# Rank products by high and low parts, and the last tile in three pieces

## The chip, the cores and the metric

The kernel runs on one core of a Trainium2 chip. The metric is the device time of one execution in microseconds, median of the runs. Some parts of the argument rest on one profiled execution, whose own time is given beside them.

## What is computed

`x` holds 64 batches of 64 channels by 1024 columns. Each batch is first mixed over its channels with a 64 x 64 matrix of its own (eight matrices, weighted by a softmax of a small network on `cond`), then multiplied by a 1024 x 1024 weight with a bias, plus a low-rank term (rank 16) whose adapter is chosen by the batch's number; the result is added to `x`.

```python
agg_w = einsum('bk,koi->boi', att, weight); agg_b = att @ bias_k
h = einsum('boi,bih->boh', agg_w, x) + agg_b[:, :, None]
y = einsum('bsd,od->bso', h, W) + bias
lo = einsum('bsr,bor->bso', einsum('bsd,brd->bsr', h, A[adapter]), B[adapter])
out = x + y + where(use_lora, lo, 0)
```

## The kernel before, in words

Two batches make a tile of 128 rows; there are 32 tiles and 16 pairs of tiles. The kernel turns the order round: it multiplies `x` with the weight first (`W` and the three `A` together, 1072 columns) and mixes the channels after. Every fp32 operand is split into a high part, rounded to the reduced-precision type fp32r, and a low part, the difference; a product is then three fp32r matmuls (high x high, high x low, low x high). Pairs 0 and 1 are plain products. From pair 2 (`PLAIN_PAIRS`) to pair 15 (`LAST`) a pair is made by seven products of quarter blocks, P1, P2, P6, P7, P5, P3, P4 in this order, whose sums VectorE forms (`make_c11`, `make_u2`, ... `make_c21`). A product has two parts of 268 columns, each 12 matmuls (`product`, L1267). Pair 2 and pair 15 have bodies of their own, pairs 3 to 14 run in a loop (`all_pairs`).

Mixing a pair lags behind its product. `mix_z(q, i, h)` (L1306, L1313) multiplies the block-diagonal mixing matrix `blk` of tile i of pair q with `z`, the parts of the product, in halves of 512 columns, and adds the rank term from `t_parts`. `mix_p(q, i)` (L1285) makes the mixed rank columns: `p_sel` (128 x 96, made by `p_chain` on VectorE from the product's last 48 columns) times `blk_f`, in fp32. ScalarE (`t_high`, L699) and VectorE (`t_low`, L965) split the result into `t_parts`. VectorE adds x to each half (`add_x`, L976), and SyncE stores it. Each engine works through a list written by hand, and semaphores order them: `x.wait_ge(sem, n)` holds an engine up, and with it all that it has behind.

In the loop, TensorE runs for pair q: P1; `mix_p(q-1, 1)`, `mix_p(q-1, 0)`; P2; `mix_z(q-1, 0, 0)`; P6; `mix_z(q-1, 0, 1)`; P7; `mix_z(q-1, 1, 0)`; P5, P3, P4; `mix_z(q-1, 1, 1)`. VectorE runs at the pair's start: z of 21, `left_low` of A22, z of 22, `blk_low(q-1, 1)` (L959), `t_low` twice; and after P3: `make_c12`, `p_12`, `make_c21` part 0, `left_low` of A12, `make_c21` part 1, z of 12, `left_low` of S2, `left_sum` of S4, `add_x(q-1, 1, 1)`. ScalarE makes the high parts ahead of each. SyncE loads x for the next pair after the low part of A22 is there (`load_raw`), and reloads `blk_f`, the rank rows and the x to be added as their readers finish.

Pair 15 ends with P4 in two parts, the two `mix_p(15, i)` about them, and then four `mix_z`, those of tile 31 in the place of the product group (`group_x`) after a wait for the last quarter's low parts (`last_lo_ready`); its x lies in `xo[:, 1]`, loaded by `reload_x(LAST, 1)`. The last halves are added and stored one by one (L592).

Of the kernel before, what the change touches and what calls it, by code (L numbers as in the profile page):

```python
# [7 lines left out]
HID = 1024  # L8
# [4 lines left out]
P = 128  # L13
# [4 lines left out]
LR = NLORA * RANK  # L18
# [72 lines left out]
def adaln_ffn(nc, x, x_t, cond_pack, b2, mixw, bias_k, wa, up_b, b_rows, w_rows, a_rows, starts, consts, out):  # L91
# [14 lines left out]
    with ctx:  # L106
# [73 lines left out]
        b_cols = sb("b_cols", [P, WN, LR])  # L180
# [145 lines left out]
        p_ready = [sem(f"p_ready{i}") for i in range(2)]  # L326
        t_mixed = sem("t_mixed")
# [40 lines left out]

        def blk_by(q, i):

            return q * 2 + (i + 1)

        def half_by(q, i, h):

            return q * 4 + (2 * i + h + 1)

# [16 lines left out]
        def _(sp):  # L393
# [177 lines left out]
            def body(q):  # L571
                if is_pair(q, PLAIN_PAIRS):
                    reload_x(1, 1)
                else:
                    store(q - 2, 1)
                    if not is_pair(q, LAST):

                        sp.wait_ge(xs_lo_ready["A22"], split_by(q))
                        load_raw(q + 1)
                    reload_x(q - 1, 1)  # L580
                    refill(q - 1, 1)
                if not is_pair(q, LAST):
                    sp.wait_ge(xs_lo_ready["S4"], split_by(q))
                    load_raw12(q + 1)
                first_tile(q)

            all_pairs(sp, body)
            reload_x(LAST, 1)
            for i in range(2):
                for h in range(NH):  # L590
                    sp.wait_ge(half_added, half_by(LAST, i, h))
                    sp.dma_start(out[TILES - 2 + i][:, HALVES[h]], xo[:, i, HALVES[h]]).then_inc(stored[i], 16)  # L592
            for i in range(2):
                sp.wait_ge(stored[i], 16 * (LAST + NH))
# [26 lines left out]
        def _(act):  # L621
# [196 lines left out]
            def body(q):  # L818
                more = not is_pair(q, LAST)
                z21_high(q - 1)  # L820
# [3 lines left out]
                blk_high(q - 1, 1)  # L824
# [28 lines left out]
        def _(dve):  # L853
# [102 lines left out]

            def blk_low(q, i):
# [15 lines left out]
            def add_x(q, i, h, result=None):  # L973
                dve.wait_ge(x_in[i], (q + 1) * 16)
                dve.wait_ge(half_done, half_by(q, i, h))
                dve.tensor_tensor(xo[:, i, HALVES[h]], out_ps[h][:] if result is None else result, xo[:, i, HALVES[h]],  # L976
                                  ALU.add).then_inc(half_added, 1)
# [137 lines left out]
            def body(q):  # L1115
                more = not is_pair(q, LAST)
                if is_pair(q, PLAIN_PAIRS):
# [66 lines left out]
                if more:  # L1184
                    make_c21(q, 0)
                    left_low(q + 1, "A12")
                    make_c21(q, 1)
                    z_low(q, "12", u[:, 0, :, :])
                    left_low(q + 1, "S2")
                    left_sum(q + 1, "S4")  # L1190
                    add_x(q - 1, 1, 1)
                else:
# [15 lines left out]
        def _(pe):  # L1208
# [66 lines left out]

            def mix_p(q, i):
# [10 lines left out]
            def mix_z(q, i, h):  # L1287
                very_last = is_pair(q, LAST) and i == 1
                if h == 0:
                    pe.wait_ge(blk_lo_ready, blk_by(q, i))  # L1290
                    if very_last:
                        pe.wait_ge(last_lo_ready, NPART)
                    else:
                        pe.wait_ge(z_lo_ready["11" if i == 0 else "21"], q + 1)
                else:
                    pe.wait_ge(z_lo_ready["12" if i == 0 else "22"], q + 1)
                if very_last:

                    result = group_x[:, h, :]
                    pe.wait_ge(c12_made, q)  # L1300
                else:
                    result = out_ps[h][:]
                    if not (is_pair(q, 0) and i == 0):
                        pe.wait_ge(half_added, half_by(q, i, h) - 2)
# [8 lines left out]
                pe.matmul(result, t_parts[0:UP_ROWS, i, :], b_sel[0:UP_ROWS, i, HALVES[h]],  # L1313
                          start=False, stop=True).then_inc(half_done, 1)
# [57 lines left out]
            def body(q):  # L1372
# [19 lines left out]
                for i in (1, 0):  # L1392
                    mix_p(q - 1, i)
# [14 lines left out]
                mix_p(q, 0)  # L1408
                product(q, "P4", 1)
                for i in range(2):  # L1410
                    for h in range(NH):
                        mix_z(q, i, h)
# [56 lines left out]
```

## Time and profile before

| | |
|---|---|
| time, median of 3 runs | 426.42 us (425.97 to 426.63) |
| the profiled execution | 426.37 us |
| its span, first to last instruction | 424.5 us |
| busy: TensorE / its weight loads | 99% / 96% |
| busy: VectorE / ScalarE / GpSimd | 75% / 38% / 1% |
| DMA | 76.69 MB, mean 181 GB/s |
| granted TensorE clock | 0.999 of 2.4 GHz |

Busy is the share of the span in which an engine has an instruction in work. TensorE's matmuls overlap, and so do its weight loads; what one costs is read from the distance between starts, not from its length. The same holds for VectorE, whose next operation starts before the one before has ended. Operations of a queue (TensorE's sequencer, SyncE) stand under the engine's name with a q.

### The profile page before, as it was taken

Reading aid. Unit: us, or ns where it says so; the run is one execution under the profiler, and the core shown is the slowest. Engines: PE = TensorE matmul, PEld = TensorE weight load, DVE = VectorE, ACT = ScalarE, POOL = GpSimd, SP = SyncE. Lnnn points to the kernel's source line nnn. Section 1 sums busy time; section 2 is a strip of 40 time slices with the busy share of each in tenths; the row PEclk is TensorE's granted clock in tenths of the full one; section 3 lists DMA queues with packets and bytes.
Section 4 is the critical chain, followed back from the end, with each engine's and each line's share of the span. In section 5 each row is a group of like instructions: output and inputs, shape, how many; then the busy total and the mean of one; then the engine's idle time right before and its main releaser. Section 6 shows DMA issues by size and latency. Waiting matters only on the chain.

```text
span 424.5 us, 9786 instructions
## 1 busy us (share of the span) xinstructions
PE 420.1 (99%) x3176; PEld 406.0 (96%) x3176; DVE 318.9 (75%) x607; ACT 159.8 (38%) x305; POOL 4.0 (1%) x16
## 2 busy tenths in 40 slices
PE   9999999999999999999999999999999999999996
PEld 9999998999999999999999999999999999999995
DVE  3698967987776868767696776869677685967666
ACT  4778883342331414233141422414132241413311
POOL 2001000000000000000000000000000000000000
PEclk9999999999999999999999999999999999999999
DMA  7997846848464363845536374563637546364455
GB/s 259 315 307 170 294 138 220 269 141 240 145 186 147 118 206 108 238 144 173 160 110 196 125 239 143 160 173 109 188 134 221 160 137 187 111 191 138 145 177 203
DMA packets 37504, 76.69 MB, mean 181 GB/s; under 512 B 14808, under 2 KB 17020, under 8 KB 37488
## 3 DMA queue, kind: packets, MB, share of 16 engines
q1 hardware_dynamic: 37200, 75.93, 57.8%
q10 hardware_dynamic: 288, 0.55, 0.4%
q8 instruction: 9, 0.15, 0.2%
q14 instruction: 7, 0.06, 0.0%
HBM read 57.69 MB, written 18.77 MB: 180 GB/s over the span
## 4 chain that ended last, share of the span: by engine, by line
PE 99%; DVE 0%; issue 0%; DVEq 0%
PE group_a L1267 39%; PE group_x L1267 29%; PE out_ps L1306 10%; PE group_x L1240 6%; PE group_a L1240 6%; PE out_ps L1313 3%; PE spare_ps L1211 2%; PE t_ps L1285 1%; PE spare_ps L1285 1%; PE spare_ps L1330 0%; PE out_ps L1330 0%; PE group_x L1306 0%; DVE xo L976 0%; PE group_x L1313 0%; PE t_ps L1319 0%; PE out_ps L1365 0%
## 5 line engine op out<-in xcount | busy, mean ns | idle before, releaser
L1267 PE MATMUL group_a<-wa_hi,xs 128*128 128x268 f32 x896 | 175.7, 287 | 0.0
L1267 PEld LDWEIGHTS group_a<-wa_hi,xs 128*128 128x128 f32 x896 | 143.4, 188 | 1.8
L1267 PE MATMUL group_x<-wa_hi,xs 128*128 128x268 f32 x672 | 132.4, 287 | 0.0
L1267 PE MATMUL group_a<-wa_lo,xs 128*128 128x268 f32 x448 | 128.2, 286 | 0.0
L1267 PEld LDWEIGHTS group_x<-wa_hi,xs 128*128 128x128 f32 x672 | 107.5, 188 | 0.7
L648 ACT ACTIVATE xs<-raw 128x512 fp32r<-128x512 f32 x84 | 52.5, 626 | 121.9 <-PE group_x L1267 80.9
L1267 PE MATMUL group_x<-wa_lo,xs 128*128 128x268 f32 x336 | 96.2, 286 | 0.0
L1267 PEld LDWEIGHTS group_a<-wa_lo,xs 128*128 128x128 f32 x448 | 84.5, 189 | 1.7
L656 ACT ACTIVATE z_hi<-u 128x536 fp32r<-128x536 f32 x44 | 28.6, 653 | 94.7 <-PE out_ps L1313 83.0
L1267 PEld LDWEIGHTS group_x<-wa_lo,xs 128*128 128x128 f32 x336 | 63.3, 188 | 0.7
L901 DVE TENSOR_TENSOR xs<-raw,xs 128x512 fp32r<-128x512 f32 x84 | 57.7, 688 | 2.2 <-ACT xs L648 2.1
L976 DVE TENSOR_TENSOR xo<-out_ps,xo 128x512 f32<-128x512 f32 x62 | 42.3, 686 | 4.5 <-PE out_ps L1313 3.6
L942 DVE TENSOR_TENSOR z_lo<-u,z_hi 128x536 fp32r<-128x536 f32 x44 | 31.2, 710 | 0.0
L924 DVE TENSOR_TENSOR u<-group_a,u 128x536 f32<-128x536 f32 x14 | 10.0, 717 | 25.5 <-PE group_a L1267 25.5
L1240 PE MATMUL group_x<-wa_hi,xs 128*128 128x268 f32 x144 | 25.8, 292 | 0.0
L1240 PE MATMUL group_a<-wa_hi,xs 128*128 128x268 f32 x144 | 25.3, 288 | 0.0
L1306 PE MATMUL out_ps<-z_hi,blk_hi 128*128 128x512 f32 x62 | 24.6, 396 | 0.0
L1306 PE MATMUL out_ps<-z_lo,blk_hi 128*128 128x512 f32 x62 | 24.5, 395 | 0.0
L1306 PE MATMUL out_ps<-z_hi,blk_lo 128*128 128x512 f32 x62 | 24.5, 395 | 0.0
L1313 PE MATMUL out_ps<-b_sel,t_parts 104*128 104x512 f32 x62 | 24.5, 395 | 0.0
L919 DVE TENSOR_TENSOR u<-group_x,u 128x536 f32<-128x536 f32 x14 | 10.0, 717 | 17.9 <-PE group_x L1267 17.9
L1240 PEld LDWEIGHTS group_x<-wa_hi,xs 128*128 128x128 f32 x144 | 21.4, 188 | 0.4 <-issue 0.2
(141 smaller groups left out, 464.8 us busy)
## 6 DMA issues: line engine op xcount, KB each, us to landing
xo<-in_x SPq DMA_DIRECT2D x32, 512.0 KB, 4.1
out<-xo SPq DMA_DIRECT2D x30, 512.0 KB, 2.7
b_sel<-up_scratch SPq DMA_DIRECT2D x64, 192.0 KB
raw<-in_x_t SPq DMA_DIRECT2D x36, 256.0 KB, 4.4
raw<-in_x_t SPq DMA_DIRECT2D x14, 512.0 KB, 5.4
wn_sb<-in_w_rows SPq DMA_DIRECT2D x8, 512.0 KB, 7.5
w_raw<-in_wa SPq DMA_DIRECT2D x6, 536.0 KB, 9.7
mix_scratch<-mix SPq DMA_DIRECT2D x1, 1024.0 KB, 6.4
```

The source lines that it names most:

```text
L648: act.activation(xs[:, PLACE[name], 0, :], left_raw(name), ACT.Copy).then_inc(xs_hi_ready[name], 1)
L656: act.activation(quad(z_hi, name), source, ACT.Copy).then_inc(z_hi_ready[name], 1)
L901: dve.tensor_tensor(xs[:, place, 1, :], left_raw(name), xs[:, place, 0, :].bitcast(F32), ALU.subtract).then_inc(xs_lo_ready[name], 1)
L919: dve.tensor_tensor(u[:, 2, :, :], acc_x, u[:, 0, :, :], ALU.add).then_inc(u3_made, 1)
L924: dve.tensor_tensor(u[:, 0, :, :], acc_a, u[:, 0, :, :], ALU.add).then_inc(u4_made, 1)
L942: dve.tensor_tensor(quad(z_lo, name), source, quad(z_hi, name).bitcast(F32), ALU.subtract).then_inc(z_lo_ready[name], 1)
L976: dve.tensor_tensor(xo[:, i, HALVES[h]], out_ps[h][:] if result is None else result, xo[:, i, HALVES[h]], ALU.add).then_inc(half_added, 1)
L1211: pe.matmul(spare_ps[:, 0:P], idle[:], idle[:], start=True, stop=True)
L1240: mm = pe.matmul(group[:, part, 0:PART], xs[:, place, x_part, own], w_part[:, c, cols], start=(j == 0 and c == 0 and k == 0), stop=(j == 1 ...
L1267: mm = pe.matmul(group[:, part, 0:PART], xs[:, place, x_part, own], w_part[:, c, cols], start=(c == 0 and k == 0), stop=(c == HK - 1 and k ...
L1306: pe.matmul(result, blk[:, i, :], z[:, i, HALVES[h]], start=k == 0, stop=False)
L1313: pe.matmul(result, t_parts[0:UP_ROWS, i, :], b_sel[0:UP_ROWS, i, HALVES[h]], start=False, stop=True).then_inc(half_done, 1)
```

## The change

Two things change.

The rank products of pairs 2 to 14 (`mix_p_split`) are made by parts: `p_sel` is split into `p_hi` (ScalarE, `p_high`) and `p_lo` (VectorE, `p_low`), and with the `blk_hi` and `blk_lo` that the mixing needs anyway three fp32r matmuls take the place of one in fp32. So `blk` of tile 1 has to be split before the rank product: `blk_high(q-1, 1)` and `blk_low(q-1, 1)` move to the front of a pair's work on ScalarE and VectorE. The new tiles take the place of `b_cols`, which is done with by then. Pairs 0, 1 and 15 keep the fp32 product.

The very last tile is made in three pieces: columns 536 to 1024, 0 to 268 and 268 to 536. The first needs only the quarter 22 and goes between the parts of P4, the second goes after P4 and ahead of tile 30, the third after tile 30. Its x is fetched into `raw[:, 1]` in pair 15's body, once A22's low part is made, and the result is added there and stored from there.

```diff
+        b_place = slab("b_slab", WN * LR * 4)
+        p_hi = at("p_hi", [P, 2, MISC], b_place, F32R)
+        p_lo = at("p_lo", [P, 2, MISC], b_place + 2 * MISC * 4, F32R)
+        last_pieces = [(slice(HC, HID), group_x[:, 0, 0:HID - HC]),
+                       (slice(0, PART), group_x[:, 1, 0:PART]),
+                       (slice(PART, HC), t_ps[:, 0:PART])]
+        END = [("last", 0), ("last", 1), ("half", 0), ("half", 1), ("last", 2)]
 # SyncE, body(q)
                     sp.wait_ge(xs_lo_ready["S4"], split_by(q))
                     load_raw12(q + 1)
+                else:
+                    sp.wait_ge(xs_lo_ready["A22"], split_by(LAST))
+                    sp.dma_start(raw[:, 1, :], x[TILES - 1]).then_inc(raw_in, 16)
                 first_tile(q)
-            reload_x(LAST, 1)
-            for i in range(2): ... the four halves
+            for n in range(2):
+                store_last(n)
+            for h in range(NH): ... the two halves of tile 30
+            store_last(2)
 # ScalarE
+            def p_high(q, i):
+                act.wait_ge(p_ready[i], q + 1)
+                if is_pair(q, PLAIN_PAIRS):
+                    act.wait_ge(b_red_ready, 1)
+                else:
+                    act.wait_ge(t_mixed, tile_by(q - 1, i))
+                act.activation(p_hi[:, i, :], p_sel[:, i, :], ACT.Copy).then_inc(p_hi_ready, 1)
             def body(q):
+                if not is_pair(q, PLAIN_PAIRS):
+                    blk_high(q - 1, 1)
                 z21_high(q - 1)
...
                 z22_high(q - 1)
-                blk_high(q - 1, 1)
+                if is_pair(q, PLAIN_PAIRS):
+                    blk_high(1, 1)
...
                     blk_high(q, 0)
+                    p_high(q, 1)
                     left_high(q + 1, "A12", (q, "P3"))
                     z12_high(q)
+                    p_high(q, 0)
                     left_high(q + 1, "S2", (q, "P6"))
 # VectorE
+            def p_low(q, i):
+                dve.wait_ge(p_hi_ready, p_by(q, i))
+                dve.tensor_tensor(p_lo[:, i, :], p_sel[:, i, :], p_hi[:, i, :].bitcast(F32), ALU.subtract).then_inc(p_lo_ready, 1)
+            def add_last(n):
+                cols, result = last_pieces[n]
+                dve.wait_ge(raw_in, split_by(LAST) * 32 + 16)
+                dve.wait_ge(half_done, end_by("last", n))
+                dve.tensor_tensor(raw[:, 1, cols], result, raw[:, 1, cols], ALU.add).then_inc(half_added, 1)
             def body(q):
+                blk_low(q - 1, 1)
                 z_low(q - 1, "21", u[:, 2, :, :])
                 left_low(q, "A22")
                 z_low(q - 1, "22", c22_raw[:])
-                blk_low(q - 1, 1)
...
                     make_c21(q, 0)
+                    p_low(q, 1)
                     left_low(q + 1, "A12")
                     make_c21(q, 1)
                     z_low(q, "12", u[:, 0, :, :])
+                    p_low(q, 0)
                     left_low(q + 1, "S2")
...
                     z21_low_last(0)
+                    add_last(0)
                     make_c21(q, 1)
                     z21_low_last(1)
+                    add_last(1)
                     for h in range(NH):
                         add_x(q, 0, h)
-                    for h in range(NH):
-                        add_x(q, 1, h, group_x[:, h, :])
+                    add_last(2)
 # TensorE
+            def mix_p_split(q, i):
+                pe.wait_ge(p_lo_ready, p_by(q, i))
+                pe.wait_ge(blk_lo_ready, blk_by(q, i))
+                pe.wait_ge(t_lo_ready, tile_by(q - 1, i))
+                for k, (p_part, blk) in enumerate(((p_hi, blk_hi), (p_hi, blk_lo), (p_lo, blk_hi))):
+                    mm = pe.matmul(tile_ps[i][0:MISC, 0:P], p_part[:, i, :], blk[:, i, :], start=k == 0, stop=k == 2)
+                mm.then_inc(t_mixed, 1)
+            def mix_last(n): ... waits, and four matmuls as in mix_z, on last_pieces[n]
                 for i in (1, 0):
-                    mix_p(q - 1, i)
+                    mix_p_split(q - 1, i)
                 products(q, "P2")
...
                 mix_p(q, 0)
+                mix_last(0)
                 product(q, "P4", 1)
-                for i in range(2):
-                    for h in range(NH):
-                        mix_z(q, i, h)
+                mix_last(1)
+                for h in range(NH):
+                    mix_z(q, 0, h)
+                mix_last(2)
```

## Rows read from the trace of the kernel before

**Rows 1.** The page, chain that ended last: shares of the span by engine.

```profile
PE 99%; DVE 0%; issue 0%; DVEq 0%
```

**Rows 2.** Busy time by stretch, one steady pair: each engine's busy us and instructions.

```profile
119.95:144.90 24.95, 24.95 (x191) 24.23 (x190) 18.77 (x39) 7.93 (x16) 0.00 (x0) 1.00 0.54 162
```

**Rows 3.** Line 1285, the fp32 rank products: ns min/median/max, first and last start.

```profile
L1285 PEld LDWEIGHTS t_ps<-blk_f,p_sel x32: 159/163/163, 47.0 to 415.3; 128*96 128x96 f32 x32
```

**Rows 4.** Timeline, TensorE's weight loads about a pair's rank products: start, us.

```profile
119.95 0.29 PEld L1285 LDWEIGHTS spare_ps<-blk_f,p_sel 128*96 128x96 f32 x2
120.18 0.27 PEld L1285 LDWEIGHTS t_ps<-blk_f,p_sel 128*96 128x96 f32 x2
120.40 0.19 PEld L1267 LDWEIGHTS group_x<-wa_hi,xs 128*128 128x128 f32 x1
120.51 0.19 PEld L1267 LDWEIGHTS group_x<-wa_lo,xs 128*128 128x128 f32 x1
120.64 0.19 PEld L1267 LDWEIGHTS group_x<-wa_hi,xs 128*128 128x128 f32 x1
```

**Rows 5.** Timeline, weight loads: the last rank product, reached by an idle TensorE.

```profile
415.25 0.24 PEld L1285 LDWEIGHTS t_ps<-blk_f,p_sel 128*96 128x96 f32 x2
```

**Rows 6.** Lines 1283, 1284 (117 to 121 us) and 1300: TensorE's sequencer.

```profile
L1283 PEldq FUSED_REGOPS  x1: 37/37/37, 117.9 to 117.9; - x1
...
L1284 PEldq FUSED_REGOPS  x1: 51/51/51, 118.0 to 118.0; - x1
...
L1300 PEldq EVENT_SEMAPHORE  x2: 51/1215/2379, 416.7 to 419.3; - x2
```

**Rows 7.** Timeline, VectorE through a pair boundary: start, us, idle before.

```profile
110.45 0.72 DVE L924 TENSOR_TENSOR u<-group_a,u 128x536 f32<-128x536 f32 x1 [1.94 <-PE group_a L1267]
...
112.45 0.26 DVE L952 TENSOR_TENSOR p_sel<-p_sum,const_all 128x96 f32<-128x96 f32 x1
112.62 0.69 DVE L901 TENSOR_TENSOR xs<-raw,xs 128x512 fp32r<-128x512 f32 x1
...
119.27 0.71 DVE L942 TENSOR_TENSOR z_lo<-u,z_hi 128x536 fp32r<-128x536 f32 x1
...
121.12 0.29 DVE L959 TENSOR_TENSOR blk_lo<-blk_f,blk_hi 128x128 fp32r<-128x128 f32 x1
```

**Rows 8.** Timeline, ScalarE at the same boundary.

```profile
115.33 0.62 ACT L648 ACTIVATE xs<-raw 128x512 fp32r<-128x512 f32 x1
117.31 0.65 ACT L656 ACTIVATE z_hi<-u 128x536 fp32r<-128x536 f32 x1 [1.36 <-PE out_ps L1313]
```

**Rows 9.** Timeline, VectorE in the last 9 us.

```profile
415.77 0.34 DVE L965 SCALAR_TENSOR_TENSOR t_parts<-t_parts,const_all,spare_ps 96x128 fp32r<-96x128 f32 x1
...
417.66 0.43 DVE L938 TENSOR_TENSOR u<-group_a,u 128x268 f32<-128x268 f32 x1
418.59 0.44 DVE L970 TENSOR_TENSOR z_lo<-u,z_hi 128x268 fp32r<-128x268 f32 x1 [0.50 <-ACT z_hi L687]
418.94 1.28 DVE L976 TENSOR_TENSOR xo<-out_ps,xo 128x512 f32<-128x512 f32 x2
...
421.33 0.69 DVE L976 TENSOR_TENSOR xo<-group_x,xo 128x512 f32<-128x512 f32 x1 [0.24 <-PE group_x L1313]
```

**Rows 10.** Timeline, TensorE's matmuls in the last 8 us.

```profile
418.67 0.39 PE L1313 MATMUL out_ps<-b_sel,t_parts 104*128 104x512 f32 x1
...
419.44 0.39 PE L1306 MATMUL group_x<-z_lo,blk_hi 128*128 128x512 f32 x1
```

**Rows 11.** Line 592, the last four stores: the issue's ns, first and last start.

```profile
L592 SPq DMA_DIRECT2D out<-xo x4: 332/338/344, 419.7 to 422.1; - x4
...
DMA to landing us min/median/max: 2.0/2.0/2.1
```

**Rows 12.** Timeline, SyncE: the block loads of pair 15.

```profile
400.51 2.43 SPq L414 DMA_DIRECT2D blk_f<-mix_scratch x4
```

More of the change, by code:

```diff
@@ L367, in tile_by, with p_by @@
             return q * 2 + (2 - i)
+        def p_by(q, i):
+            return q * 2 + (2 - i - 2 * PLAIN_PAIRS)
         def blk_by(q, i):
@@ L584, in body, with store_last @@
                     load_raw12(q + 1)
+                else:
+                    sp.wait_ge(xs_lo_ready["A22"], split_by(LAST))
+                    sp.dma_start(raw[:, 1, :], x[TILES - 1]).then_inc(raw_in, 16)
                 first_tile(q)
             all_pairs(sp, body)
-            reload_x(LAST, 1)
-            for i in range(2):
-                for h in range(NH):
[L591 to L594, printed above, removed]
+            def store_last(n):
+                sp.wait_ge(half_added, end_by("last", n))
+                cols, _ = last_pieces[n]
+                sp.dma_start(out[TILES - 1][:, cols], raw[:, 1, cols]).then_inc(stored[1], 16)
+            for n in range(2):
+                store_last(n)
+            for h in range(NH):
+                sp.wait_ge(half_added, end_by("half", h))
+                sp.dma_start(out[TILES - 2][:, HALVES[h]], xo[:, 0, HALVES[h]]).then_inc(stored[0], 16)
+            store_last(2)
+            sp.wait_ge(stored[0], 16 * (LAST + NH))
+            sp.wait_ge(stored[1], 16 * (LAST + len(last_pieces)))
         @block.gpsimd
@@ L971, in z21_low_last, with add_x @@
                                   ALU.subtract).then_inc(last_lo_ready, 1)
-            def add_x(q, i, h, result=None):
+            def add_x(q, i, h):
                 dve.wait_ge(x_in[i], (q + 1) * 16)
-                dve.wait_ge(half_done, half_by(q, i, h))
-                dve.tensor_tensor(xo[:, i, HALVES[h]], out_ps[h][:] if result is None else result, xo[:, i, HALVES[h]],
-                                  ALU.add).then_inc(half_added, 1)
+                dve.wait_ge(half_done, end_by("half", h) if is_pair(q, LAST) else half_by(q, i, h))
+                dve.tensor_tensor(xo[:, i, HALVES[h]], out_ps[h][:], xo[:, i, HALVES[h]], ALU.add).then_inc(half_added, 1)
+            def add_last(n):
[3 more added lines that the diff above has]
+                dve.tensor_tensor(raw[:, 1, cols], result, raw[:, 1, cols], ALU.add).then_inc(half_added, 1)
             def make_masks():
@@ L1185, in body @@
                     make_c21(q, 0)
+                    p_low(q, 1)
                     left_low(q + 1, "A12")
@@ L1188, in body @@
                     z_low(q, "12", u[:, 0, :, :])
+                    p_low(q, 0)
                     left_low(q + 1, "S2")
@@ L1287, in mix_z @@
             def mix_z(q, i, h):
-                very_last = is_pair(q, LAST) and i == 1
                 if h == 0:
                     pe.wait_ge(blk_lo_ready, blk_by(q, i))
[L1291 to L1294, printed above, removed]
+                    pe.wait_ge(z_lo_ready["11" if i == 0 else "21"], q + 1)
                 else:
                     pe.wait_ge(z_lo_ready["12" if i == 0 else "22"], q + 1)
[L1297 to L1304, printed above, removed]
+                result = out_ps[h][:]
+                if not (is_pair(q, 0) and i == 0):
+                    pe.wait_ge(half_added, half_by(q, i, h) - 2)
                 for k, (blk, z) in enumerate(((blk_hi, z_hi), (blk_hi, z_lo), (blk_lo, z_hi))):
@@ L1313, in mix_z, with mix_last @@
                 pe.matmul(result, t_parts[0:UP_ROWS, i, :], b_sel[0:UP_ROWS, i, HALVES[h]],
+                          start=False, stop=True).then_inc(half_done, 1)
+            def mix_last(n):
+                cols, result = last_pieces[n]
+                if n == 0:
+                    pe.wait_ge(blk_lo_ready, blk_by(LAST, 1))
+                    pe.wait_ge(z_lo_ready["22"], LAST + 1)
+                    pe.wait_ge(c12_made, LAST)
+                else:
+                    pe.wait_ge(last_lo_ready, n)
+                    pe.wait_ge(t_lo_ready, tile_by(LAST, 0))
+                for k, (blk, z) in enumerate(((blk_hi, z_hi), (blk_hi, z_lo), (blk_lo, z_hi))):
+                    pe.matmul(result, blk[:, 1, :], z[:, 1, cols], start=k == 0, stop=False)
+                if n == 0:
+                    pe.wait_ge(up_in[1], (LAST + 1) * 16 * UP_DMAS)
+                    pe.wait_ge(t_lo_ready, tile_by(LAST, 1))
+                pe.matmul(result, t_parts[0:UP_ROWS, 1, :], b_sel[0:UP_ROWS, 1, cols],
                           start=False, stop=True).then_inc(half_done, 1)
@@ L1408, in body @@
                 mix_p(q, 0)
+                mix_last(0)
                 product(q, "P4", 1)
-                for i in range(2):
-                    for h in range(NH):
-                        mix_z(q, i, h)
+                mix_last(1)
+                for h in range(NH):
+                    mix_z(q, 0, h)
+                mix_last(2)
             all_pairs(pe, body)
```

6 lines of the change are left out of this document (5 added, 1 removed).

## The prediction

> **What bounds the kernel now.** I read the chain of work that ended last first: TensorE makes up 99% of it [rows 1]. The busy time by stretch then says whether the chain is held up inside the pairs: one steady pair takes 24.95 us, and TensorE is busy for 24.95 of them [rows 2] (two more pairs show the same). So a TensorE slot made shorter or longer in the middle pairs goes straight into the end, and VectorE, ScalarE and the queue of SyncE count only where they release TensorE later than it arrives. After that I read TensorE's weight loads one by one around a rank product [rows 4], VectorE's order of work through the pair boundary [rows 7], and last the end, where VectorE's last add and the last store lie behind TensorE [rows 9 to 11]. The profiled execution took 426.37 us with a span of 424.5, so 1.87 us lie around the span and stay; the median of the runs is 426.42. The sum is made against 426.37. A measurement of this kernel tells about 0.2% (0.85 us) from no change.
>
> **Rank products in the pairs 2 to 14 (13 pairs, 26 products).** Removed are 26 fp32 products, each recorded as two weight loads of 96 columns and two matmuls of 128 columns. Added are 78 reduced-precision matmuls of 128 columns, each with a weight load of its own.
> The slot now: the first load of the first product starts at 119.95, the product P2's second load at 120.51, so 0.56 us [rows 4].
> The slot then: what a short matmul costs is set by the slower of its stream and the next load. A load of 96 columns, when nothing else holds it, takes 0.08: two loads in 0.24, one of them 0.16 long [rows 3, 5]. A stream of 128 columns at the rate of the product's 268 columns in 0.13 (120.51 to 120.64, [rows 4]) is about 0.06 (estimate). So the loads decide: 0.13 to the second load, which still waits for P1's last matmul, five more steps of 0.08 to P2's first load, and 0.11 from there to its second one (120.40 to 120.51 [rows 4]): 0.65 in place of 0.56. Per pair +0.085, times 13 **+1.1 us**.
> No row shows a reduced-precision matmul of fewer than 268 columns. Ends: if streams alone counted, 0.13 + 5 x 0.06 + 0.11 = 0.54, that is -0.3 us in all; if such a short stream ran at the pace of the fp32 pass of 128 columns (0.11, the steps in [rows 4]), 0.13 + 5 x 0.11 + 0.11 = 0.79, +3.0 us. I take 0.08, since its row is a load of exactly this width.
> The trace shows a product of two passes of 0.11 here. The Trainium skill, "FP8 and Floating Point Precision", section "TensorE Precision Notes", counts true FP32 as four passes through the array, so that three single passes would be a quarter less: 0.11 of the 0.44 us that the two products hold, or -1.4 us in all, where the row on the loads gives +1.1. That rule counts streams only; it is a rival below, with the row's own numbers.
>
> **The wait that comes with it.** The fp32 product read `blk_f` and `p_sel`, both long there. The split one waits for `p_lo` and `blk_lo` of both tiles. When are they there? VectorE runs without a gap worth the name from `make_u4` at 110.45, which P5's end releases, until after this point; so its work is a fixed distance behind P5, as TensorE's is. `blk_low(q-1, 1)` moves from 121.12 to the place of the z subtraction at 119.27 [rows 7]. Two `p_low` of 96 columns are put in ahead of it; a 96-column operation holds VectorE for 0.17 (112.45 to 112.62 [rows 7]). So `blk_low` starts at 119.27 + 0.34 = 119.61 and ends 0.29 later at 119.90. TensorE's first rank load stands at 119.95 [rows 4]: the cover is 0.05 us, about a semaphore's way.
> That counts twice, because TensorE's sequencer runs ahead: it handled the waits of this product at 117.9 to 118.0, two microseconds before its load [rows 6]. Now it is stopped there until 119.9 or so, as it was for 2.38 us near the end (L1300, [rows 6]), and what is queued behind, the six small matmuls and all of P2, is then handed out in real time. The two sequencer operations of one product stand 0.1 apart [rows 6]. The new function has three waits on computed values, so I count one more operation for the first tile after the release (first load at about 120.04, its matmul 0.05 late) and two to three for the second tile (0.2 to 0.3, of which 0.16 lie under the small matmuls: 0.05 to 0.14). Ends: 0, if these waits ride in the matmul itself, and 0.25 per pair, if all operations are exposed. I take 0.12, near the row on the spacing: times 13 **+1.6 us**.
> Everything else of this part is hidden. ScalarE: `blk_high(q-1, 1)` takes z21's place at 117.31, and `p_high(q, 0)` holds up the copy of S2 at 115.33 [rows 8] until `p_12` is done, some 0.5 us; VectorE wants that copy only after its second `p_low`, over a microsecond later. VectorE's A22 subtraction moves by about 0.55 us and with it SyncE's next x load, behind which the stores and refills of the pair are queued; VectorE stood idle before `make_u4` for 1.94 us [rows 7], which takes that up. If that cover were gone, 0.5 us a pair would show.
>
> **The end.** Order now: P4 part 1, two halves of tile 30, two of tile 31. The last tile had to wait for z21: its second matmul came at 419.44, where 418.67 plus two matmuls of 512 columns (0.24 each at the rate of [rows 4]) gives 419.15; 0.3 us lost [rows 10]. Then: 488 columns of tile 31 between the parts of P4, 268 columns after, tile 30, and 268 columns last. The columns are the same, 4 x 1024 for each tile, so TensorE ends earlier by the lost 0.3 less up to 0.1, which the first piece may lose waiting for `t_low` (until 416.11 [rows 9], a few hundredths before or after its last matmul is due): -0.2. VectorE: its second `z21_low` comes after P4 part 1, which ends 0.92 later (four matmuls of 488 columns at that rate); some 0.3 of it VectorE was late by itself before, so I put it at 419.2 instead of 418.59; then an add of 268 columns (0.35 between starts, as the like row of 0.43), two of 512 (0.60 between starts) and the last of 268, 0.43 long in place of 0.69 [rows 9]: start 419.2 + 0.35 + 0.35 + 0.60 + 0.65 = 421.15, end 421.6 against 422.0. The last store takes 134 KB instead of 256. It may be held up by the store issued just before it; the landing of 2.0 us [rows 11] I take as 1.9. In all **-0.45 us**, between -0.2 (issue held up, landing as long) and -0.7.
> The early x: one more issue on SyncE's queue (0.34 [rows 11]) and 512 KB go ahead of the block loads of pair 15 at 400.51 [rows 12]; their readers stand after P7, and the load it replaces came at the queue's end. Nothing on the path. If `blk` came late, ScalarE and then `make_u3` would be held up first.
>
> **Sum.** 426.37 + 1.1 + 1.6 - 0.45 = 428.6 us, 0.5% slower than the median.
>
> **The rivals.**
> A. The waits cost nothing: they ride in the matmul, or VectorE is a tenth earlier. For it: 0.05 us of cover is there by the sum. Against: the sequencer's rows, two microseconds ahead. 426.37 + 1.1 - 0.45 = 427.0, no difference that can be measured. Chance 0.20.
> B. Faster: streams set the price, not loads. One mechanism: an fp32 product holds 0.22 us, which is four streams of 128 columns at 0.055 to 0.06, and the split one has three; 0.33 for 0.44 us per pair, -1.4 us; with the end 426.37 - 1.4 - 0.45 = 424.5. It decides where a load of 96 columns hides under a stream of 0.06. Against: the loads 0.08 apart [rows 5]. Chance 0.08.
> C. Short reduced-precision matmuls run slower than their columns. At the fp32 pass, 0.11: +3.0, and then the sequencer's operations are half hidden (+0.6): 426.37 + 3.0 + 0.6 - 0.45 = 429.5; chance 0.07. At a whole fp32 product each, 0.22: 0.13 + 6 x 0.22 = 1.45 per pair, +11.6 us, 437.5; chance 0.07. No row excludes it; the rows at 268 columns say nothing for it.
> The forecast keeps 0.58.
>
> **How the numbers follow.** The likeliest case alone, with its bounds (wait 0.05 to 0.25 a pair, end -0.2 to -0.7), is 427.4 to 430.5. The range takes in A and the first part of C: 426.7 to 430.5, which leaves out B and the second part of C, 0.15. Faster by over 0.2%: B, 0.08. Within 0.2%: A, 0.20. Slower: the forecast and C, 0.72.
>
> **What would show it.** Right: rank loads 0.08 apart, 0.65 or more from the first one to P2's second; a gap in TensorE's loads at the first rank product or between the tiles; the sequencer's operations of the new function standing just ahead of the loads instead of two microseconds; a steady pair of 25.1 to 25.2 us; the last add of 0.43 us ending some 0.4 sooner after TensorE's start of P4 than before. Wrong: loads 0.06 apart (B), matmuls 0.11 or 0.22 apart (C), a pair of 25.03 (A). An end that gained nothing would point to the store before the last one, and a pair of over 25.3 us to a wait that I have not seen, first of all the next x load.

## The result and the profile after

The changed kernel takes 429.1 us (median of 6 runs, 429.0 to 429.52) against 426.27 us (425.83 to 426.63) before: ratio 1.0067, 95% interval 1.0057 to 1.0078. It is slower by 0.7%, and the time lies 0.5 us above the forecast of 428.6. The profiled execution took 429.0 us with a span of 427.26, against 426.37 and 424.54: 2.6 us and 2.7 us more.

The chain and the steady pair of the kernel after, to be held against [rows 1, 2]. First the page's chain, by engine:

```profile
PE 98%; DVE 1%; issue 0%; DVEq 0%
```

Then the busy time by stretch, over one steady pair (window, its length, then each engine's busy us with instructions: TensorE, its loads, VectorE, ScalarE, GpSimd; granted clock, DMA share, GB/s):

```profile
120.00:145.13 25.13, 25.13 (x192) 24.39 (x191) 19.10 (x40) 8.51 (x19) 0.00 (x0) 1.00 0.53 161
```

TensorE is still the chain, and a pair takes 25.13 us in place of 24.95, at the same granted clock of 1.00. So the loss is made in the pairs. TensorE's weight loads at one pair's rank products answer [rows 4] (start, us):

```profile
145.67 0.19 PEld L1329 LDWEIGHTS group_a<-wa_hi,xs 128*128 128x128 f32 x1
145.88 0.16 PEld L1344 LDWEIGHTS spare_ps<-blk_hi,p_hi 128*96 128x96 f32 x1
145.96 0.16 PEld L1344 LDWEIGHTS spare_ps<-blk_lo,p_hi 128*96 128x96 f32 x1
146.04 0.17 PEld L1344 LDWEIGHTS spare_ps<-blk_hi,p_lo 128*96 128x96 f32 x1
146.18 0.16 PEld L1344 LDWEIGHTS t_ps<-blk_hi,p_hi 128*96 128x96 f32 x1
146.26 0.16 PEld L1344 LDWEIGHTS t_ps<-blk_lo,p_hi 128*96 128x96 f32 x1
146.34 0.17 PEld L1344 LDWEIGHTS t_ps<-blk_hi,p_lo 128*96 128x96 f32 x1
146.43 0.19 PEld L1329 LDWEIGHTS group_x<-wa_hi,xs 128*128 128x128 f32 x1
146.54 0.19 PEld L1329 LDWEIGHTS group_x<-wa_lo,xs 128*128 128x128 f32 x1
```

I call the stretch from P1's last load (145.67) to P2's second one (146.54) the junction. It is 0.87 us here and was 0.69 before. Its steps, start to start, are 209, 82, 83, 134, 81, 83, 85 and 112 ns; before they were 125, 127, 108, 109, 109 and 110. Three things are to be seen: six steps of a short load in place of four fp32 passes; 209 in place of 125 ns ahead of the first load; and 134 in place of some 83 ns between the two tiles.

TensorE's sequencer at the same place answers [rows 6] (three waits a product; ns, then first and last start):

```profile
L1340 PEldq FUSED_REGOPS  x1: 37/37/37, 143.7 to 143.7; - x1
L1340 PEldq ALU_OP  x1: 32/32/32, 145.9 to 145.9; - x1
...
L1341 PEldq ALU_OP  x2: 32/32/32, 143.8 to 146.0; - x2
...
L1342 PEldq FUSED_REGOPS  x1: 51/51/51, 145.8 to 145.8; - x1
L1342 PEldq ALU_OP  x1: 32/32/32, 146.1 to 146.1; - x1
```

It handles the first two waits of the first tile at 143.7 and 143.8, two microseconds ahead of the load, as before. Then it is stopped: the next operation stands at 145.8, and the three of the second tile follow 0.1 us apart from 145.9 to 146.1, beside the loads. VectorE shows what it was stopped for, to be held against [rows 7]:

```profile
144.85 0.68 DVE L1027 TENSOR_TENSOR xo<-out_ps,xo 128x512 f32<-128x512 f32 x1
145.46 0.28 DVE L1010 TENSOR_TENSOR blk_lo<-blk_f,blk_hi 128x128 fp32r<-128x128 f32 x1
```

`blk_low` ends at 145.74. P1's last load at 145.67 plus the usual step of 0.126 gives 145.80: the operand is there 0.06 us before TensorE wants it, and the load still comes 0.08 late, at 145.88. That is 0.14 us after `blk_low` has ended, and in each of the 12 pairs of the loop it is the same 0.14.

The first of the 13 pairs is another matter. Its weight loads, then (second fence) VectorE at the same time:

```profile
94.67 0.19 PEld L1329 LDWEIGHTS group_a<-wa_hi,xs 128*128 128x128 f32 x1
95.54 0.16 PEld L1344 LDWEIGHTS spare_ps<-blk_hi,p_hi 128*96 128x96 f32 x1 [0.69 <-issue]
```

```profile
94.52 0.69 DVE L1027 TENSOR_TENSOR xo<-out_ps,xo 128x512 f32<-128x512 f32 x1
95.12 0.29 DVE L1010 TENSOR_TENSOR blk_lo<-blk_f,blk_hi 128x128 fp32r<-128x128 f32 x1
```

Here TensorE would have loaded at 94.80, `blk_low` ends at 95.41, and the load comes at 95.54: 0.75 us late, and again 0.14 after `blk_low`. The junctions of the trace, all 13: 1.63 us in this pair (before 0.69, so +0.94), 0.86 to 0.90 in the next 11 (+0.18 each, in two of them up to +0.21), 0.78 in the last one (+0.10). Together +3.05. The profiled spans differ by 2.7; TensorE's first junction began 0.2 earlier than before, and the end gave 0.05 (below). The 0.07 that is left over lies between the junctions, and no row shows why.

In the last of the 13, whose code stands behind the loop with constants for its waits, the sequencer's row is another:

```profile
L1342 PEldq EVENT_SEMAPHORE  x2: 51/1056/2062, 395.0 to 397.1; - x2
```

It is stopped there for 2.06 us and the wait of the second tile follows in one operation. `blk_low` ends at 397.00, P1's last load stands at 396.94, and the first rank load comes at 397.07, after the usual step of 0.13: with the operand 0.06 us ahead, as in the steady pairs, this stop costs nothing. The load follows `blk_low` after 0.07 us here, where it takes 0.14 in the loop, with one more operation of the sequencer (the one at 145.8 above) in between. VectorE's and TensorE's rows:

```profile
396.71 0.29 DVE L1010 TENSOR_TENSOR blk_lo<-blk_f,blk_hi 128x128 fp32r<-128x128 f32 x1
...
397.07 0.16 PEld L1344 LDWEIGHTS spare_ps<-blk_hi,p_hi 128*96 128x96 f32 x1
```

The end, against [rows 9 to 11]: VectorE, then TensorE's last matmul, then the stores of line 619 (`raw`; the issue's ns, first and last start).

```profile
421.94 0.44 DVE L1021 TENSOR_TENSOR z_lo<-u,z_hi 128x268 fp32r<-128x268 f32 x1 [0.49 <-ACT z_hi L721]
422.30 0.43 DVE L1034 TENSOR_TENSOR raw<-group_x,raw 128x268 f32<-128x268 f32 x1
422.64 1.49 DVE L1027 TENSOR_TENSOR xo<-out_ps,xo 128x512 f32<-128x512 f32 x2
424.05 0.43 DVE L1034 TENSOR_TENSOR raw<-t_ps,raw 128x268 f32<-128x268 f32 x1
```

```profile
423.54 0.28 PE L1395 MATMUL t_ps<-b_sel,t_parts 104*128 104x268 f32 x1
```

```profile
L619 SPq DMA_DIRECT2D out<-raw x3: 344/344/455, 421.1 to 424.5; - x3
...
DMA to landing us min/median/max: 1.8/2.0/2.3
```

With the 2.77 us taken off by which TensorE's work ahead of the end has moved, TensorE's last matmul starts 0.07 sooner than before, VectorE's last add ends 0.32 sooner (424.48 less 2.77, against 422.02), and the last store is issued 0.29 sooner. But that store lands 2.26 us after its issue, where the last one before took 2.02: 0.24 of it is lost again, and 0.05 us remain.

### The profile page after: what moved, and what is told of

Read it like the earlier page. It is cut to its first block, busy times and chain, and to the rows that moved or that the text cites. A ratio compares the mean times of both kernels' runs of the same rounds, so it can differ in the third digit from the quotient of the medians.

```text
span 427.3 us, 9952 instructions
## 1 busy us (share of the span) xinstructions
PE 422.3 (99%) x3206; PEld 408.2 (96%) x3206; DVE 323.0 (76%) x634; ACT 167.5 (39%) x331; POOL 3.5 (1%) x16
## 4 chain that ended last, share of the span: by engine, by line
PE 98%; DVE 1%; issue 0%; DVEq 0%
PE group_a L1329 38%; PE group_x L1329 29%; PE out_ps L1368 10%; PE group_x L1302 6%; PE group_a L1302 6%; PE out_ps L1375 3%; PE spare_ps L1273 2%; PE t_ps L1344 1%; PE spare_ps L1344 1%; PE spare_ps L1412 0%; PE out_ps L1412 0%; DVE xo L1027 0%; PE group_x L1391 0%; PE t_ps L1356 0%; DVE z_lo L989 0%
```

## The experiments

Each ran beside the kernel before on the same chip, and the ratio is to that. The ratio and, behind it, its 95% interval need not be the quotient of the two medians given.

**The loads without the wait** (`early_blk`). In both bodies `blk_low` of the tile moves from the pair's start to the pair before, behind the subtraction for S2, so that it is over long before the rank products.

```diff
                     left_low(q + 1, "S2")
+                    blk_low(q, 1)
                     left_sum(q + 1, "S4")
...
-                blk_low(q - 1, 1)
                 z_low(q - 1, "21", u[:, 2, :, :])
```

> The changed kernel with blk_low(q, 1) moved one subtraction and one add ahead of the pair's end on VectorE, so that it ends a microsecond before TensorE arrives; nothing else. My theory: the wait goes and only the loads stay: loads 0.08 apart with no gap at the first one or between the tiles, 0.77 us from P1's last load to P2's second instead of 0.87, a steady pair of 25.03 us, 427.3 us. Rival 1 (the wait alone made the loss, the split itself costs nothing): 426.2 us and 24.95 us a pair. Rival 2 (the sequencer's extra operations are exposed whether or not it is ahead): 428.5 us, the gap between the tiles still 0.13.

Measured: 427.59 us (427.09 to 428.4) against 426.18, ratio 1.0036 (1.0023 to 1.0048). TensorE's loads:

```profile
144.52 0.19 PEld L1330 LDWEIGHTS group_a<-wa_hi,xs 128*128 128x128 f32 x1
144.65 0.17 PEld L1345 LDWEIGHTS spare_ps<-blk_hi,p_hi 128*96 128x96 f32 x1
144.78 0.16 PEld L1345 LDWEIGHTS spare_ps<-blk_lo,p_hi 128*96 128x96 f32 x1
144.86 0.16 PEld L1345 LDWEIGHTS spare_ps<-blk_hi,p_lo 128*96 128x96 f32 x1
144.94 0.17 PEld L1345 LDWEIGHTS t_ps<-blk_hi,p_hi 128*96 128x96 f32 x1
```

Every one of the 13 junctions, the first pair's too, is 0.786 us: 126, 128, 82, 83, 85, 85, 85, 112 ns. No gap ahead of the first load, none between the tiles, and the sequencer's operations stand at 142.7 to 143.6 again. So the loads alone cost 0.786 - 0.689 = 0.097 us a pair, 1.26 in all, and what the change has above that, 3.05 - 1.26 = 1.79 us, belongs to the wait: 0.84 (1.63 - 0.79) of it in the first pair.

**The wait without the loads** (`waits_only`). The three waits stay, behind them stands the old fp32 product.

```diff
-                for k, (p_part, blk) in enumerate(((p_hi, blk_hi), (p_hi, blk_lo), (p_lo, blk_hi))):
-                    mm = pe.matmul(tile_ps[i][0:MISC, 0:P], p_part[:, i, :], blk[:, i, :], start=k == 0, stop=k == 2)
-                mm.then_inc(t_mixed, 1)
+                pe.matmul(tile_ps[i][0:MISC, 0:P], p_sel[:, i, :], blk_f[:, i, :], start=True, stop=True).then_inc(t_mixed, 1)
```

> The changed kernel with the fp32 product put back behind the new waits: p_high, p_low and the moved block split still run, their results are waited for and not used by TensorE in the middle pairs. My theory: the wait's price stands by itself: first load 0.08 late, then three sequencer operations of 0.1 of which 0.22 lie under two fp32 passes, so 0.16 a pair, and 0.8 at the first pair: 428.9 us. The rival (the loads are the whole price, waits are nothing): 426.2 us.

Measured: 428.15 us (427.87 to 428.43) against 426.18, ratio 1.0046 (1.0029 to 1.0062). Loads of a steady pair:

```profile
145.36 0.19 PEld L1329 LDWEIGHTS group_a<-wa_hi,xs 128*128 128x128 f32 x1
145.56 0.24 PEld L1343 LDWEIGHTS spare_ps<-blk_f,p_sel 128*96 128x96 f32 x2
145.86 0.24 PEld L1343 LDWEIGHTS t_ps<-blk_f,p_sel 128*96 128x96 f32 x2
```

The first load is 0.20 us behind P1's last, 0.08 late; the two tiles stand 0.30 apart where they stood 0.23 [rows 4]. The junction is 0.79 to 0.83 in the steady pairs (+0.105 to +0.14, I had expected 0.16), 1.47 in the first, and unchanged (0.688) in the last one. Nothing but the wait differs from the old product here, so it is the wait, and not the split as such, that makes the gaps. The two experiments don't add up exactly: with fp32 products the wait costs 0.12 a pair in the mean, with split ones 0.18 - 0.097 = 0.085. The steps say why. With split products the gap between the tiles is 134 - 83 = 0.05, with fp32 ones 217 - 108 = 0.11: three matmuls cover more of the second tile's sequencer operations than two passes do. From the first tile's first load to the second tile's it is 0.30 us in both. And in both the load that follows the late first one comes 82 instead of 126 ns later, which gives 0.045 back.

**One wait for both tiles** (`one_wait`). The waits stand ahead of the first product only, for the later of the two tiles' counts; the second product has none.

```diff
-                pe.wait_ge(p_lo_ready, p_by(q, i))
-                pe.wait_ge(blk_lo_ready, blk_by(q, i))
-                pe.wait_ge(t_lo_ready, tile_by(q - 1, i))
+                if i == 1:
+                    pe.wait_ge(p_lo_ready, p_by(q, 0))
+                    pe.wait_ge(blk_lo_ready, blk_by(q, 1))
+                    pe.wait_ge(t_lo_ready, tile_by(q - 1, 0))
```

> The changed kernel with the three waits of the second tile's rank product left out and the first tile's three waits set to cover both tiles (each counter rises in the order tile 1, tile 0 or past it, so three waits hold all six conditions). My theory: the 0.13 between the tiles in place of 0.08 is the sequencer's three operations there, handed out in real time; without them it is 0.08, the first load stays 0.08 late, a steady pair is 25.08 us, 428.5 us. The rival (the gap is TensorE waiting for the second tile's data): 0.13 and 429.1 us as in the changed kernel.

Measured: 428.65 us (428.48 to 428.81) against 426.18, ratio 1.0058 (1.0041 to 1.0075), whose interval overlaps that of the change; the trace tells them apart.

```profile
145.46 0.19 PEld L1329 LDWEIGHTS group_a<-wa_hi,xs 128*128 128x128 f32 x1
145.66 0.16 PEld L1345 LDWEIGHTS spare_ps<-blk_hi,p_hi 128*96 128x96 f32 x1
145.75 0.16 PEld L1345 LDWEIGHTS spare_ps<-blk_lo,p_hi 128*96 128x96 f32 x1
145.83 0.17 PEld L1345 LDWEIGHTS spare_ps<-blk_hi,p_lo 128*96 128x96 f32 x1
145.91 0.17 PEld L1345 LDWEIGHTS t_ps<-blk_hi,p_hi 128*96 128x96 f32 x1
```

The last load of the first tile and the first of the second stand 85 ns apart, like the other loads; the first load is as late as before (207 ns). The junction is 0.823. So the 0.05 between the tiles is the second product's sequencer operations, given out in real time after the stop, and the 0.08 ahead of the first load is the stop itself. Of the 0.087 a steady pair loses to the wait (0.083 + 0.050 - 0.046), this edit gives back 0.05.

**A narrower load** (`narrow`). `early_blk`, with the rank products over 32 of the 96 columns; the stream stays 128 columns long. The rank rows of the other two groups are not computed, so its time is that of a kernel which lacks them.

```diff
-                    mm = pe.matmul(tile_ps[i][0:MISC, 0:P], p_part[:, i, :], blk[:, i, :], start=k == 0, stop=k == 2)
+                    mm = pe.matmul(tile_ps[i][0:SR, 0:P], p_part[:, i, 0:SR], blk[:, i, :], start=k == 0, stop=k == 2)
```

> early_blk with the rank products of the middle pairs cut to their first 32 of 96 columns (the other two groups of rank rows are not computed there), so that a weight load is a third as long and the stream of 128 columns stays. My theory: loads set the 0.082 of early_blk, a short stream costs its columns; the steps become the stream, 0.055 to 0.06, P1's last load to P2's second 0.65 us, a steady pair of 24.91 us, 425.8 us. Rival 1 (a short reduced-precision matmul takes 0.08 by itself, whatever its load): nothing changes, 0.786 and 427.5 us. Rival 2 (it streams at the fp32 pass's pace, 0.11): impossible beside steps of 0.082, but then 0.92 us.

Measured: 426.24 us (425.58 to 427.0) against 426.44, ratio 0.9999 (0.999 to 1.0008).

```profile
144.44 0.11 PEld L1345 LDWEIGHTS spare_ps<-blk_hi,p_hi 128*32 128x32 f32 x1
144.57 0.11 PEld L1345 LDWEIGHTS spare_ps<-blk_lo,p_hi 128*32 128x32 f32 x1
144.63 0.11 PEld L1345 LDWEIGHTS spare_ps<-blk_hi,p_lo 128*32 128x32 f32 x1
144.69 0.11 PEld L1345 LDWEIGHTS t_ps<-blk_hi,p_hi 128*32 128x32 f32 x1
```

The steps are 58 to 62 ns in place of 82 to 85, with the same stream; the junction is 0.658, which is 0.03 below that of the kernel before, and a steady pair takes 24.93 us. So it is the width of the load that sets the 0.083, and a stream of 128 columns takes no more than 0.06. (The result of such a product has 32 rows instead of 96, too; no run changes that without the load.) The same run settles both disputed rivals: the streams of rival B are as short as it says, but at 96 columns the loads don't hide under them; and a short reduced-precision matmul isn't slower than its columns (C).

**The split with the old end** (`split_only`) and **the new end with the fp32 products** (`end_only`). The first takes out the three pieces, the early x load and the stores from `raw`; the second puts `mix_p` back in the loop and `blk_high` and `blk_low` back in their old places:

```diff
                 for i in (1, 0):
-                    mix_p_split(q - 1, i)
+                    mix_p(q - 1, i)
```

> The changed kernel with the end of before: split rank products and moved block split alone. My theory: all of the loss is here, 429.1 us (426.27 plus 1.1 for the loads, plus 1.9 for the wait, less what the start differs from run to run). The rival, by which the new end costs time: 428.0 us or less.

Measured: 429.23 us (428.75 to 429.8), ratio 1.0066 (1.0049 to 1.0083): all of the loss is there without the new end. The steady junctions are those of the change (0.86 to 0.89). The first pair's is 1.53 where the change has 1.63: its gap between the tiles is 134 ns, and 223 ns in the change. Why that one gap differs, no run shows. In its profiled run, the longest of the four, the old end lost time at a place that the new one no longer has:

```profile
422.13 1.29 DVE L1016 TENSOR_TENSOR xo<-out_ps,xo 128x512 f32<-128x512 f32 x2 [0.33 <-DMA xo<-in_x]
424.17 1.29 DVE L1016 TENSOR_TENSOR xo<-group_x,xo 128x512 f32<-128x512 f32 x2 [0.75 <-DMA xo<-in_x]
```

A store issued at 415.82 took 5.1 us to land, the reload of `xo` waited for it, and VectorE's last adds waited for the reload. Whether the other three executions had such a store, no trace shows; the new end, with its x fetched early into `raw`, doesn't hang on it for the last tile.

> The kernel before with the new end alone: rank products stay fp32, the last tile in three pieces with its early x. My theory: the end gives back under 0.1 us, because the last store, issued 0.38 us behind a store of 256 KB, lands later than one alone: 426.2 us, no difference that can be measured, and the last landing about 2.2 us after its issue. The rival: the end is worth the 0.45 us of the prediction and something in the pairs eats it: 425.8 us. Steady pairs of 24.95 us under both.

Measured: 426.23 us (425.96 to 426.56) against 426.18, ratio 1.0 (0.999 to 1.0009). The new end alone brings nothing that can be told. Its last add ends at 421.35, its last store is issued at 421.41, and the issue takes 454 ns and the landing 2.26 us, as in the change:

```profile
L619 SPq DMA_DIRECT2D out<-raw x3: 343/344/454, 418.0 to 421.4; - x3
...
DMA to landing us min/median/max: 1.7/2.0/2.3
```

**What holds up the last store.** Three edits of `end_only`. In `end_two` the second piece goes behind the halves of tile 30, so that the store ahead of the last one is of 134 KB and not of 256; in `end_alone` tile 30's second half isn't stored at all (that part of the output stays unwritten); in `end_act` the last store is issued from ScalarE's queue.

```diff
-        END = [("last", 0), ("last", 1), ("half", 0), ("half", 1), ("last", 2)]
+        END = [("last", 0), ("half", 0), ("half", 1), ("last", 1), ("last", 2)]
```

> end_only with the second piece of the last tile moved behind tile 30's halves, so that two pieces of 268 columns are made, added and stored last, and the store ahead of the last one has 134 KB instead of 256. My theory (the last landing waits for the store just ahead): last add starts 0.18 us sooner, as VectorE has no half of 512 columns right ahead of it, and the landing falls from 2.26 to about 2.0: 425.8 us. The rival (a second store close ahead costs the same whatever its size): 426.05 us, landing 2.26.

Measured: 426.21 us (425.84 to 427.19) against 426.44, ratio 0.9997 (0.9988 to 1.0006). The smaller store ahead was no help: the last one lands after 2.45 us, with 0.49 between the two issues. Six kernels, the change among them, have a store of 256 KB 0.38 ahead, and there the last landing ranges from 2.20 us (`narrow`) to 2.50 (`one_wait`); so 2.45 is not shorter, and that it is longer than 2.26 is not shown. VectorE's last add ended 0.11 sooner after its last z21 subtraction than in `end_only` (2.43 against 2.54 us), because its 512-column adds no longer waited; the time shows nothing of it.

```diff
-            for h in range(NH):
+            for h in range(1):
                 sp.wait_ge(half_added, end_by("half", h))
...
             store_last(2)
-            sp.wait_ge(stored[0], 16 * (LAST + NH))
+            sp.wait_ge(stored[0], 16 * (LAST + 1))
```

> end_only without the store of tile 30's second half (256 KB of the output are not written). My theory: the store ahead is what makes the last one late; alone it lands 1.75 us after its issue, as the 134 KB piece stored 1.6 us after another does in end_only, and its issue takes 0.34 in place of 0.45: 0.5 us less, 425.7 us. The rival (the last landing is long because it is the last, or of its short rows): 2.2 us still, 426.2 us.

Measured: 425.99 us (425.62 to 426.69) against 426.44, ratio 0.9992 (0.9983 to 1.0002).

```profile
L619 SPq DMA_DIRECT2D out<-raw x3: 333/343/344, 418.4 to 421.8; - x3
...
DMA to landing us min/median/max: 1.7/1.9/2.0
```

With no store in the 1.1 us ahead of it, the last issue takes 333 ns and the store lands after 1.92 us. I had expected 1.75; 1.92 is about what the prediction had assumed (1.9). It is below the 2.20 to 2.50 of all six kernels with a store just ahead. So that store costs about 0.3 us from issue to landing (0.34 against `end_only`), of which 0.12 is the longer issue. This is read from one trace; the interval of the time includes no difference.

```diff
-            store_last(2)
...
+                    act.wait_ge(half_added, end_by("last", 2))
+                    cols, _ = last_pieces[2]
+                    act.dma_start(out[TILES - 1][:, cols], raw[:, 1, cols]).then_inc(stored[1], 16)
```

> end_only with the last store issued by ScalarE's queue in place of SyncE's. My theory (transfers meet behind the issue): the issue is no longer held up behind SyncE's last one and takes 0.34 in place of 0.45, the landing stays over 2.1 us: 426.1 us. The rival (it is SyncE's queue that is in the way): landing 1.75 us, 425.7 us.

Measured: 426.2 us (425.81 to 426.47) against 426.44, ratio 0.9997 (0.9988 to 1.0007). The last store on its own queue, ScalarE's:

```profile
L892 ACTq DMA_DIRECT2D out<-raw x1: 364/364/364, 421.7 to 421.7; - x1
...
DMA to landing us min/median/max: 2.2/2.2/2.2
```

The issue falls to 364 ns, but from issue to landing it stays at 2.24. So most of what the neighbour costs in landing does not come from sharing SyncE's queue; where it arises, no run here shows.

## Why the prediction was right, and where its terms were off

**The direction and the time** hold: 429.1 lies in the range, near the forecast of 428.6. All three terms came out higher than forecast, by 0.16 (loads), 0.19 (wait) and 0.40 us (end), and the sum is off by only 0.5 in part because TensorE's first rank products of the pairs also came 0.2 sooner, which has nothing to do with the change's terms. That the wait came so near is luck in part: it was 0.72 too low in the first pair and 0.5 too high over the other twelve.

**The loads.** Forecast +0.085 a pair and +1.1 in all; `early_blk` shows +0.097 and +1.26. The slot from the first rank load to P2's second one came to 0.66 for a forecast of 0.65 (128 + 82 + 83 + 85 + 85 + 85 + 112 ns); the rounded terms of the forecast add up to 0.64. The choice between the ends, by the row on a load of the same width, was right, and `narrow` shows why: at 32 columns the same slot is 0.53, which is the lower end (0.54) of the estimate by streams alone. The loads of 96 columns stand 82 to 85 ns apart. The Trainium skill, "TensorE: Matmul & The Clock Gate", section "LDWEIGHTS (loading the stationary operand)", gives a load as its columns divided by 1.2, in ns: 80 for 96 columns; these rows agree.

**The wait.** Forecast +1.6 as 13 equal pairs at 0.12; the traces show +1.79 as 0.84 in the first pair, 11 pairs at about 0.085, and next to nothing in the last one. The mechanism in the steady pairs is the forecast one: `blk_low` was put at 0.05 us ahead of TensorE's load, and is 0.06 ahead (145.74 against 145.80); the sequencer loses its lead of two microseconds; a late first load (forecast at 120.04 for 119.95, of which 0.05 reach its matmul; measured 0.083, of which 0.037 are left after the next step of 82 in place of 128 ns) and a gap between the tiles (forecast 0.05 to 0.14, measured 0.050) follow. So a steady pair pays somewhat less than the 0.12 that was taken. The last pair bears the forecast's reason out from the other side: where a wait takes one operation and not several on computed values, the same cover was enough (0.07 us from operand to load in place of 0.14). That is read from rows; no run changed the kind of wait by itself.
The step that failed is "times 13". The fixed distance between VectorE's work and TensorE's was read at one boundary and taken for all. The first pair's body is another one: its rank products follow the body of pair 2, which is written out by itself, and there the last `mix_z` (four matmuls of 512 columns, 0.93 us) stands ahead of P4 and not behind it. VectorE, which runs through without a gap in the steady pairs, waits there for both halves of P4 (0.58 and 0.28 us idle ahead of the `group_a` subtractions at 90.68 and 92.17), and when P4 is over TensorE has only P1 left before the rank products. So it comes to them earlier against VectorE, and its first load is 0.75 us late. In the trace of the kernel before, VectorE's row that `blk_low` now stands ahead of (`z_low`, 95.16) lies 0.16 behind that pair's first rank load (95.00), where in the steady pair of [rows 4, 7] it lies 0.68 ahead (119.27 against 119.95):

```profile
95.00 0.29 PEld L1285 LDWEIGHTS spare_ps<-blk_f,p_sel 128*96 128x96 f32 x2
...
95.16 0.71 DVE L942 TENSOR_TENSOR z_lo<-u,z_hi 128x536 fp32r<-128x536 f32 x1
```

That is 0.84 between the two. One of the two `p_low` falls into VectorE's second wait for P4 (0.45 us before, 0.28 now) and takes 0.17 off, so `blk_low` should end 0.67 later against TensorE than in a steady pair, and it does: 0.61 behind instead of 0.06 ahead. With the 0.14 from operand to load this makes the load 0.75 late; the gap between the tiles adds 0.14, and 0.046 comes back, which gives the 0.84 that the pair lost. The prediction didn't look there. The reason, the place of the last `mix_z`, is read from the rows; no run moves it. That it is the wait and not the body is shown by `early_blk`, whose first pair is 0.786 like the others.

**The end.** Forecast -0.45; -0.05 in the profiled runs, and nothing that can be told in `end_only`. TensorE's part came as forecast (its last matmul starts 0.07 sooner and has 268 columns in place of 512, together some 0.2). VectorE's second `z21_low`, less the 2.77, was at 419.17 for a forecast of 419.2. Its last add ended 0.32 sooner instead of 0.4, as the second add of 512 columns waited for its half (1.49 for the two, where 1.28 was the row [rows 9]). The mis-sized term is the last store's landing: 1.9 assumed, 2.26 measured. The prediction named this ("an end that gained nothing would point to the store before the last one"), and `end_alone`, at 1.92, agrees.

**The rivals.** A (waits cost nothing) is what `early_blk` would be: 427.4 by its terms (426.2 + 1.26 - 0.05), 427.59 measured; the traces of the change show the waits paid. B (streams set the price) is right about the streams and wrong about which of the two decides; with 32 columns the streams do set the steps, and even then the junction is only 0.03 shorter, 0.4 us in all, not the 1.4 that the count of streams gives, since the steps into and out of the products (126, 123 and 109 ns) don't shrink with them. The Trainium skill's count of four passes for true FP32 ("FP8 and Floating Point Precision", "TensorE Precision Notes") taken as the whole price, as rival B takes it, therefore gives the wrong sign here: the trace shows +0.097 a pair. C is excluded by the steps of 58 to 62 ns.

**What was hidden, as forecast.** The next x load and the copies for S2 show nowhere: `early_blk` keeps them as the change has them, and a pair there is 25.05 us, the 24.95 of before plus the loads' 0.097. The early x load put pair 15's blocks back without harm: `blk_high` ran at 408.02, `blk_low` at 408.36, and `make_u3` followed at 408.68, as late as before when the 2.77 us are taken off. But only 0.03 us lie between, where the kernel before had 1.3.

Of the nine kernels of the experiments none has an interval wholly below 1: none is shown to be faster than the kernel before.

## What to carry to other kernels

Before splitting an fp32 product into three reduced-precision ones, count the weight loads and not only the streams: here 128 columns stream in 0.06 us, but each pass brings its own load of 96 columns at 0.083, and six of those cost more than four fp32 passes of 0.11. An operand that arrives "just in time" for TensorE was late here: in the loop the load came 0.14 us after it, and the stop cost the sequencer the lead with which it works off the waits behind (0.09 us a pair in all). Moving the producer earlier by a microsecond took that away (`early_blk`, one moved operation, is 1.4 us above the kernel before and the change 2.8). Work out the distance between producer and reader in every body, and look at the first and the last pair of a loop apart from the steady ones. Making the last store smaller gained nothing that can be told here, with another one issued less than half a microsecond ahead of it.

## What was not expected of the hardware

- The landing of a store depends on what was issued ahead of it: a 134 KB piece landed after 1.75 us with nothing in the 1.6 us ahead (issued at 422.75 in the change; 1.74 to 1.80 in seven traces, but 2.12 in `early_blk`, where the store before it took 3.25), after 1.92 with nothing in the 1.1 us ahead (`end_alone`), 2.20 to 2.50 in six traces with a 256 KB store 0.38 ahead, 2.24 with that store on the other queue (`end_act`), and 2.45 with a 134 KB store 0.49 ahead (`end_two`).
- An issue on SyncE's queue that follows another one closely takes 0.44 to 0.46 us instead of 0.33 to 0.34 (`end_only`, `end_two`; 0.36 from ScalarE's queue).
- A load of 32 columns is recorded as 0.11 us long and one of 96 as 0.16, but their spacing is 0.06 and 0.083: the recorded length says little of what a load costs.
